# Relative scores as full-array matmuls with block-diagonal weights, and identity products ahead of the score matmuls

## The chip, the cores and the metric

The kernel runs on one core of a Trainium2 chip. The time is the device time of one execution in microseconds (us), and the number compared is the median of several runs. The core's engines run side by side and are joined by semaphores: TensorE (matmuls, results into the eight PSUM banks), VectorE, ScalarE, GpSimd, and SyncE (SP), which issues most of the transfers.

## The reference, cut to what matters

Two layers, each an attention-like part and a mixture of experts, on 16 sequences of 256 tokens with 128 features. The change lies in the attention of layer 1: 16 heads of 8 dimensions, rotary queries and keys, a relative-position term and a causal mask.

```python
q = shape(x @ w_q.T); k = shape(x @ w_k.T); v = shape(x @ w_v.T)
q = rope(q) / sqrt(8); k = rope(k)
scores = jnp.einsum('bhqd,bhkd->bhqk', q, k)
rel_idx = jnp.clip(pos[None, :] - pos[:, None], -32, 32) + 32
rel = rel_emb[rel_idx]
scores = scores + jnp.einsum('bhqd,qkd->bhqk', q, rel)
scores = jnp.where(causal, scores, -1e18)
attn = softmax(scores)
ctx = attn @ v + jnp.einsum('bhqk,qkd->bhqd', attn, rel)
out = ctx.reshape(...) @ w_o.T
```

Beyond a distance of 32 the relative vector is the same for all keys, so only a band around the diagonal needs its own bias.

## The kernel before

The work runs in stages: layer 0's scan and its experts, then layer 1's projections, its attention, its routing, its experts. The attention stage takes the sequences two at a time, as pairs 0 to 7 (`pair`, L2178). A pair has 32 combinations of sequence and head. They lie four to a group of partitions: queries and keys are bf16 tables `QG` and `KG` of 128 partitions, in which rows 32a to 32a + 31 hold one of four heads, and the free axis holds eight groups `g` of 256 queries.

Each pair has two rounds over the same 24 PSUM banks of scores, which are written one after another into a ring of five banks (`RING = 5`). Round 1 writes the scores and VectorE takes row maxima from them (L1457). Round 2 writes them again with the maxima folded into the queries, and ScalarE takes exponentials (L1011), which land transposed as `PT`. A round has six parts of four banks (`scores`, L1998; the parts are numbered 0 to 5 here). For each of the four banks TensorE waits until the ring's bank is free (`bank_free`, L1991: five banks earlier, VectorE's reduction in round 1 or ScalarE's exponential in round 2 must be done), and writes its scores: two matmuls of 256 columns (L2013, parts 0, 1, 3, 4) or four of 128 (L2018, parts 2 and 5). The four banks use four different groups of 32 rows of the array. Behind the four banks' scores come their bias matmuls (`add_bias`, L2036): 32x32 identity blocks that add the band of relative scores, 128 columns wide in parts 0, 1, 3, 4 and 256 in parts 2 and 5, and release the bank's reader.

The band itself comes from `relative_scores` (L1969), one pair ahead: eight groups `g` for pair i + 1 are computed in round 2 of pair i, and those of pair 0 beside layer 1's projections. A group takes 8 query positions x. For each x there are four matmuls (L1987), one for each of the four row groups a, each 32x32: the weights are a window of 32 columns of the table `GTB` (128 partitions, rows 32a of it hold the same relative vectors), the moving operand is 64 or 56 queries, 32 elements apart, and the output goes to every eighth word of one bank, in the partitions of a. Groups 0 to 3 have 64 columns, groups 4 to 7 have 56. VectorE turns each group into two bf16 tables (`bias_out`, L1447 and L1449), which `add_bias` reads.

In round 2 the order on TensorE is: group 0, part 0, group 1, part 1, the projection of an earlier pair (`project`, L2108, from pair 2 on), group 2, part 2, group 3, part 3, group 4, part 4, groups 5 and 6, part 5, group 7. In round 1 the weighted values (L2068, L2072) and the weighted relative vectors (L2097) of the pair before lie between the parts. Pair 7 computes no groups; its round 2 is mixed with the first work of the routing (`last_round`).

`GTB` is made by VectorE in the first turn of layer 0's experts (up to L1404, which raises `s_tb`). GpSimd between its work for layer 0's scan and the residual of layer 0's experts (L768, L772) fills `ACC` with zeros and `VT` with ones (L756, L758) and waits for the gates. SP stores the projections' parts from the buffers `HI`, `LO` and `VT` (L549, L551), waits for all stores (L563), loads the values and pair 1's queries and keys, then eleven tables for the routing and the last part (L637), and then moves pair 0's maxima (L573), for which round 2 waits.

All large buffers are regions of one SBUF tensor (`arena`), laid out by hand and reused between stages.

Of the kernel before, what the change touches and what calls it, by code (L numbers as in the profile page):

```python
# [17 lines left out]
BF16 = mybir.dt.bfloat16  # L18
# [5 lines left out]
P = 128  # L24
B, S, D = 16, 256, 128
TOK = B * S
NT = TOK // P
CH = 512
NC = TOK // CH
TPC = CH // P  # L30
# [14 lines left out]
BLK = S // REL  # L45
BX = 2 * REL - 1
BQ = 2 * REL
BG = 8
PQ = S + P
PX = PQ + REL  # L50
# [31 lines left out]
def build(nc, A, out):  # L82
    ctx = ExitStack()
    with ctx:
# [99 lines left out]
        R = Region(dense_base)  # L184
        RT_1 = R.take(2 * CH).rearrange("p (s n) -> p s n", s=2)
        RT_2 = R.take(2 * CH).rearrange("p (s n) -> p s n", s=2)
        assert R.at <= scan_end

        before_attention = max(scan_end, moe0_end)
# [27 lines left out]
        ropes = R.take(4 * S).rearrange("p (w t) -> p w t", w=4)  # L217
        rel0 = R.take(1)
        relv = R.take(HD)
        QR = R.take(2 * CH).rearrange("p (s n) -> p s n", s=2)  # L220
        KR = R.take(2 * CH).rearrange("p (s n) -> p s n", s=2)
        HI = R.take(2 * QS * CH, BF16).rearrange("p (s w n) -> p s w n", s=QS, w=2)
        LO = R.take(2 * QS * CH, BF16).rearrange("p (s w n) -> p s w n", s=QS, w=2)
        VT = R.take(QS * TPC * H * VW).rearrange("p (s t n) -> p s t n", s=QS, t=TPC)


        R = Region(attn_end)
# [13 lines left out]
        below = R.take(P)  # L241
        restart = R.take(NE)
        reach = R.take(E * KT).rearrange("p (e k) -> p e k", e=E)
        rows0 = R.take(NT * RW)
        W1S = R.take(W1W)
        cmp, cmpd = [arena[:, R.at + k * LIST * E:R.at + (k + 1) * LIST * E] for k in range(2)]
# [114 lines left out]
        s_cr = sem("s_cr")  # L361
        s_tab = sem("s_tab")
        s_tb = sem("s_tb")
        s_in = [sem("s_in0"), sem("s_in1")]
        s_vin = sem("s_vin")
        s_gen = sem("s_gen")
# [342 lines left out]
        def _(pool):  # L709
# [46 lines left out]
            nc.gpsimd.memset(ACC[:, :, :], 0.0).then_inc(s_zero, 1)  # L756
            pool.wait_ge(s_zero, 1)
            nc.gpsimd.memset(VT[:, :, :, :], 1.0).then_inc(s_vt, 1)  # L758
            pool.wait_ge(s_gl1, 16)


# [92 lines left out]
        def _(act):  # L854
# [166 lines left out]
            def rows_out(c):  # L1021
                act.wait_ge(s_back, c + 1)
                for k in range(2):
                    nc.scalar.copy(ROWS[k][:, c * TPC:(c + 1) * TPC, 0:D],
                                   back_bank(c)[:, :].rearrange("p (t d) -> p t d", t=TPC)).then_inc(s_rows, 1)

            exponentials(0)
            def deviations(n, lo, hi):
                act.wait_ge(s_mv, 3 * NC + hi)
# [789 lines left out]
        def _(pe):  # L1819
# [149 lines left out]
            def relative_scores(i, k, g):  # L1969

                if g == 0:
                    pe.wait_ge(s_in[k], (i + 2 - k) * 16)
                if g >= 2:
                    pe.wait_ge(s_bl, i * BG + g - 1)
                elif not isinstance(i, int) or i > 1:
                    pe.wait_ge(s_re, i * 4 - 5 + g)
                elif i == 1:
                    pe.wait_ge(s_bl, BG - 1 + g)
                kind = g // 4
                out = bank[5 + g % 2][:, :].rearrange("p (g b x) -> p g b x", g=PH, x=8)[:, :, 0:BLK - kind, :]  # L1980
                queries = QG[k][:, :, :].rearrange("p g (b q) -> p g b q", q=REL)[:, :, kind:BLK, :]
                for x in range(8):
                    q = g % 4 * 8 + x
                    first = BX - 32 * kind - q
                    for a in range(4):
                        rows = slice(32 * a, 32 * a + 32)
                        ins = mm(out[rows, :, :, x], GTB[rows, first:first + 32], queries[rows, :, :, q],  # L1987
                                 start=True, stop=True, skip_group_check=True)
                ins.then_inc(s_gen, 1)

            def bank_free(i, rnd, r):  # L1991

                before = 48 * i + 24 * (rnd - 1) + r - RING
                if before >= 0:
                    turn, last = before // 24, before % 24
                    pe.wait_ge(s_ex if turn % 2 else s_mx, turn // 2 * 24 + last + 1)

            def scores(i, rnd, k, part):  # L1998

                half, part = part // 3, part % 3  # L2000
                first = HALF * half + 4 * part
                for r in range(first, first + 4):
                    bank_free(i, rnd, r)
                    if r == 0 and rnd == 2:
                        pe.wait_ge(s_mr, i * 32 + 16)
                    if r == HALF and rnd == 2:
                        pe.wait_ge(s_mr, i * 32 + 32)
                    rows = slice(32 * (r % 4), 32 * (r % 4) + 32)
                    dst = ring(i, rnd, r)
                    if part < 2:  # L2010
                        for x in range(2):
                            g = 4 * half + 2 * part + x
                            mm(dst[:, x * S:(x + 1) * S], KG[k][rows, g, 0:P], QG[k][rows, g, :],  # L2013
                               start=(x == 0), stop=False, skip_group_check=True)
                    else:
                        for x in range(4):
                            g = 4 * half + x
                            mm(dst[:, x * P:(x + 1) * P], KG[k][rows, g, P:S], QG[k][rows, g, P:S],  # L2018
                               start=(x == 0), stop=False, skip_group_check=True)
                if first == 0:  # L2020
                    pe.wait_ge(s_bh if rnd == 1 else s_bl, (i + 1) * BG)
                for r in range(first, first + 4):
                    add_bias(i, rnd, r, BH[k], rnd == 1, s_r1)
                    if rnd == 2:
                        add_bias(i, rnd, r, BL[k], True, s_r2)
# [183 lines left out]
            for c in range(NC):  # L2209
# [2 lines left out]
                    third_transposes(c + 2)  # L2212
                if c == 4:
                    pe.wait_ge(s_tab, 16 * 7)
                    pe.wait_ge(s_tb, 1)
                if c >= 4:
                    for g in range(2 * c - 8, 2 * c - 6):
                        relative_scores(0, 0, g)
# [286 lines left out]
```

## Time and profile before

| | |
|---|---|
| runs | 854.05, 857.74 and 858.89 us, median 857.74 |
| profiled execution | span 855.0 us from first to last instruction; the page gives no other time for it |
| TensorE busy, weight loads | 779.9 us (91%), 544.8 us (64%) |
| VectorE, ScalarE, GpSimd busy | 582.9 us (68%), 374.3 us (44%), 261.3 us (31%) |
| L1987 (relative scores), matmuls | 63.9 us busy, 2,048 instructions |
| L2013 and L2018 (scores), matmuls | 58.5 us busy, 512; 27.9 us busy, 512 |
| L2036 (bias), matmuls | 2,304 instructions |

Matmuls overlap in the array, so the busy time of a line is the union of its instructions and no sum of durations. The clock that the profile gives for a stretch is the mean of what was granted to TensorE, 1.00 being 2.4 GHz and 0.50 being 1.2 GHz.

### The profile page before, as it was taken

The numbers are of one execution on the slowest core, as the hardware profiler recorded it, in microseconds if no ns is written. First come the engines' busy times: TensorE is split into PE (matmuls) and PEld (weight loads), VectorE is DVE, ScalarE is ACT, GpSimd is POOL, SyncE is SP. The second block draws the span as 40 slices with busy tenths as digits, with TensorE's granted clock in tenths as the row PEclk, the third lists the DMA queues.
The fourth block names the chain that finished last, engine by engine and source line by source line (L and its number), as shares of the span: only waits on it lengthen the run. The fifth ranks groups of instructions, "written<-read, shape, count | busy, mean of one in ns | idle before, by whom it ended". The sixth has DMA issues, their size and how long they took to land.

```text
span 855.0 us, 26029 instructions
## 1 busy us (share of the span) xinstructions
PE 779.9 (91%) x10367; PEld 544.8 (64%) x10367; DVE 582.9 (68%) x1640; ACT 374.3 (44%) x731; POOL 261.3 (31%) x258
## 2 busy tenths in 40 slices
PE   5689899999989988999999999988899789999996
PEld 4477556666655545556565566554566679899986
DVE  8487786666687996868788799887554823333315
ACT  3674121222237414364463654746665334445430
POOL 2590000000086530001211112113677524544540
PEclk9797999999998975869887799788999989999999
DMA  7710131427502973233413334322231448888838
GB/s 213 275 51 1 43 133 49 145 71 244 165 1 67 290 216 98 67 62 93 115 30 108 71 88 112 62 46 67 59 99 54 149 125 252 241 237 256 241 111 271
DMA packets 106752, 108.48 MB, mean 127 GB/s; under 512 B 48540, under 2 KB 92524, under 8 KB 105692
## 3 DMA queue, kind: packets, MB, share of 16 engines
q1 hardware_dynamic: 102332, 98.18, 39.5%
q0 software_dynamic: 4320, 8.89, 3.0%
q8 instruction: 73, 1.20, 0.6%
q14 instruction: 27, 0.22, 0.1%
HBM read 82.51 MB, written 44.45 MB: 148 GB/s over the span
## 4 chain that ended last, share of the span: by engine, by line
PE 61%; DVE 16%; DMA 6%; ACT 5%; issue 5%; POOL 4%; SPq 2%; POOLq 0%; DVEq 0%; ACTq 0%
PE bank L2328 7%; PE bank L2338 7%; DVE sb_arena L1457 6%; PE bank L1919 6%; PE bank L1930 6%; PE bank L1931 5%; PE bank L2068 4%; PE bank L1987 4%; PE bank L2013 3%; PE bank L2036 3%; ACT sb_arena L1011 2%; PE bank L2072 2%; PE bank L2248 2%; PE bank L2018 2%; PE bank L2258 2%
## 5 line engine op out<-in xcount | busy, mean ns | idle before, releaser
L1457 DVE TRANSPOSE_TENSOR_REDUCE sb_arena<-bank 128x16 f32<-128x512 f32 x192 | 120.3, 684 | 20.1 <-PE bank L2036 19.0
L1011 ACT ACTIVATE sb_arena<-bank 128x512 f32<-128x512 f32 x192 | 102.0, 628 | 47.8 <-PE bank L2036 47.8
L1102 ACT ACTIVATE sb_arena<-bank,sb_arena 128x256 f32<-128x256 f32 (+1 forms) x160 | 62.2, 448 | 84.7 <-PE bank L2328 84.1
L937 ACT ACTIVATE sb_arena<-bank 128x512 f32<-128x512 f32 x64 | 38.2, 597 | 138.0 <-PE bank L1931 138.0
L842 POOL DMA_INDIRECT expert_results<-sb_arena x71 | 68.1, 960 | 83.9 <-DVE sb_arena L1777 59.7
L1919 PEld LDWEIGHTS bank<-sb_arena 128*128 128x128 f32 x512 | 66.8, 193 | 40.1 <-issue 27.4
L1919 PE MATMUL bank<-sb_arena 128*128 128x128 f32 x512 | 69.5, 279 | 9.0 <-DVE sb_arena L1283 9.0
L1283 DVE TENSOR_TENSOR sb_arena<-sb_arena,bank 128x512 f32<-128x512 f32 x64 | 43.7, 684 | 45.3 <-ACT sb_arena L937 45.2
L2328 PE MATMUL bank<-sb_arena 128*128 128x256 f32 (+1 forms) x320 | 71.0, 366 | 2.5 <-DMA sb_arena<-in_w 1.4
L1347 DVE SCALAR_TENSOR_TENSOR sb_arena<-bank,sb_arena 128x128 f32<-128x128 f32 x256 | 71.6, 343 | 2.0 <-PE bank L1919 1.9
L834 POOL DMA_INDIRECT dispatched_rows<-sb_arena x64 | 63.7, 996 | 22.5 <-issue 17.7
L2338 PE MATMUL bank<-sb_arena 128*128 128x128 f32 x568 | 69.8, 275 | 0.0
L1930 PE MATMUL bank<-sb_arena 128*128 128x512 f32 x128 | 67.4, 609 | 0.0
L2338 PEld LDWEIGHTS bank<-sb_arena 128*128 128x128 f32 x568 | 66.6, 192 | 0.7
L1931 PE MATMUL bank<-sb_arena 128*128 128x512 f32 x128 | 65.9, 597 | 0.0
L2013 PE MATMUL bank<-sb_arena 32*128 32x256 bf16 x512 | 58.5, 307 | 7.2 <-DMA sb_arena<-sb_arena 3.1
L1987 PE MATMUL bank<-sb_arena 32*32 32x56 bf16 (+1 forms) x2048 | 63.9, 275 | 1.1 <-DMA sb_arena<-k_parts 1.0
L768 POOL TENSOR_TENSOR sb_TMP<-sb_arena,sb_GATE 128x256 f32<-128x256 f32 x16 | 11.3, 730 | 173.7 <-DVE sb_arena L1347 173.7
L2328 PEld LDWEIGHTS bank<-sb_arena 128*128 128x128 f32 x320 | 54.5, 194 | 9.2 <-DVE sb_arena L1767 1.7
L1447 DVE CAST sb_arena<-bank 128x512 bf16<-128x512 f32 x64 | 43.6, 681 | 21.4 <-PE bank L1987 20.7
L1987 PEld LDWEIGHTS bank<-sb_arena 32*32 32x32 bf16 x2048 | 52.0, 108 | 7.7 <-issue 3.5
L2068 PE MATMUL bank<-sb_arena 128*9 128x256 f32 x512 | 49.2, 457 | 0.3 <-issue 0.3
(286 smaller groups left out, 1333.4 us busy)
## 6 DMA issues: line engine op xcount, KB each, us to landing
sb_arena<-in_w SPq DMA_DIRECT2D x40, 578.0 KB, 5.1
dispatched_rows<-in_padding SPq DMA_DIRECT2D x8, 2064.0 KB, 9.8
sb_arena<-q_parts SPq DMA_DIRECT2D x8, 512.0 KB, 5.9
sb_arena<-k_parts SPq DMA_DIRECT2D x8, 512.0 KB, 7.1
context_rel<-sb_arena SPq DMA_DIRECT2D x256, 8.0 KB
sb_arena<-expert_results SPq DMA_DIRECT2D x16, 256.0 KB, 6.1
sb_arena<-dispatched_rows SPq DMA_DIRECT2D x31, 129.0 KB, 2.3
q_parts<-sb_arena SPq DMA_DIRECT2D x24, 128.0 KB, 3.1
```

Source lines behind the costliest of these rows:

```text
L842: nc.gpsimd.indirect_dma_start(yD[:, :], bass.IndirectOffsetOnAxis(ap=rid[:, k, r:r + 1], axis=0), YS[:, k, r, :], None).then_inc(s_yo[k], 16)
L1011: nc.scalar.activation(dst, src, ACT.Exp).then_inc(s_ex, 1)
L1347: ins = v.scalar_tensor_tensor(out=ACC[:, T, :], in0=src[:, t * D:(t + 1) * D], scalar=wstep[:, (j // NC) % 2, T:T + 1], in1=ACC[:, T, :], ...
L1457: v.tensor_reduce(dst.rearrange("p h b -> p (h b)"), ring(i, 1, r)[:, :].rearrange("p (b c) -> p b c", c=32), AX, ALU.max, apply_transpose ...
L1919: ins = mm(bank[4 + j % 4][:, t * D:(t + 1) * D], HM0[:, j % 2, t * P:(t + 1) * P], W0[:, k, 2 * F0:3 * F0], start=True, stop=True)
L1930: mm(bank[j % 2][:, :], W0[:, k, 0:F0], chunk(hT, c), start=True, stop=True)
L1931: mm(bank[2 + j % 2][:, :], W0[:, k, F0:2 * F0], chunk(hT, c), start=True, stop=True).then_inc(s_up[0], 1)
L1987: ins = mm(out[rows, :, :, x], GTB[rows, first:first + 32], queries[rows, :, :, q], start=True, stop=True, skip_group_check=True)
L2013: mm(dst[:, x * S:(x + 1) * S], KG[k][rows, g, 0:P], QG[k][rows, g, :], start=(x == 0), stop=False, skip_group_check=True)
L2068: mm(bank[5 + w % 2][32 * j:32 * j + VW, g * S:(g + 1) * S], VS[:, 2 * s, h, :], PT[:, 2 * h + s, 0:S // UN, :], start=True, stop=False, s ...
L2328: ins = mm(bank[2 * (k % 2) + b // 2][:, b % 2 * GT:b % 2 * GT + n * P], W1[:, k, b * P:(b + 1) * P], XT[:, k % 2, 0:n * P], start=True, s ...
L2338: ins = mm(bank[6 + k % 2][:, r * D:(r + 1) * D], HMT[:, k % 2, b, r * P:(r + 1) * P], W1[:, k, I1 + b * D:I1 + (b + 1) * D], start=(b == ...
```

## The change

A table `windows` of 64 matrices of 128x128 in bf16 is made once. Matrix m has on its diagonal, four times, the 32x32 window of `GTB` that begins at column m, and zeros elsewhere. GpSimd makes it: a memset, then, behind `s_tb`, four copies with a sliding window as input, 32 partitions each. With it `relative_scores` issues one 128x128 matmul for each x in place of four of 32x32; moving columns and output columns stay. The wait of TensorE for `s_tb` becomes one for the four copies.

A new function `keep_clock` issues n matmuls of 128x128 weights (`identb`, the bf16 identity) on 256 columns (the fp32 identity read as bf16) into the bank that the next score matmuls then overwrite. `scores` calls it for each bank, behind the bank's wait and ahead of the bank's score matmuls: n is 2 in both rounds of pair 0, 1 in parts 2 to 5 of round 2 of the other pairs, and otherwise 0.

Room for the table is found in the region that `HI`, `LO`, `VT`, `QR` and `KR` had; these move to a place that `PT` uses later, so ScalarE waits for all stores of the projections ahead of its first exponential.

```diff
+SL = BX + REL + 1
...
+        projections_end = R.at
+        R = Region(RT_end)
+        VT = R.take(QS * TPC * H * VW).rearrange("p (s t n) -> p s t n", s=QS, t=TPC)
         QR = R.take(2 * CH).rearrange("p (s n) -> p s n", s=2)
         KR = R.take(2 * CH).rearrange("p (s n) -> p s n", s=2)
         HI = R.take(2 * QS * CH, BF16).rearrange("p (s w n) -> p s w n", s=QS, w=2)
         LO = R.take(2 * QS * CH, BF16).rearrange("p (s w n) -> p s w n", s=QS, w=2)
-        VT = R.take(QS * TPC * H * VW).rearrange("p (s t n) -> p s t n", s=QS, t=TPC)
+        assert R.at <= early
...
+        windows = arena[:, R.at:R.at + BQ * P // 2].bitcast(BF16).rearrange("p (m x) -> p m x", x=P)
+        assert BQ * P // 2 <= NT * RW
...
             nc.gpsimd.memset(VT[:, :, :, :], 1.0).then_inc(s_vt, 1)
+            nc.gpsimd.memset(windows[:, :, :], 0.0).then_inc(s_win0, 1)
+            pool.wait_ge(s_win0, 1)
+            pool.wait_ge(s_tb, 1)
+            for a in range(4):
+                rows = GTB[REL * a:REL * a + REL, 0:REL]
+                sliding = bass.AP(rows.tensor, rows.offset, [list(rows.ap[0]), [1, BQ], [1, REL]])
+                nc.gpsimd.tensor_copy(windows[REL * a:REL * a + REL, :, REL * a:REL * a + REL], sliding
+                                      ).then_inc(s_win, 1)
+                pool.wait_ge(s_win, a + 1)
             pool.wait_ge(s_gl1, 16)
...
+            for k in range(QS):
+                act.wait_ge(s_qst[k], 16 * QD * len(range(k, NC, QS)))
             exponentials(0)
...
                     first = BX - 32 * kind - q
-                    for a in range(4):
-                        rows = slice(32 * a, 32 * a + 32)
-                        ins = mm(out[rows, :, :, x], GTB[rows, first:first + 32], queries[rows, :, :, q],
-                                 start=True, stop=True, skip_group_check=True)
+                    ins = mm(out[:, :, :, x], windows[:, first, :], queries[:, :, :, q],
+                             start=True, stop=True, skip_group_check=True)
                 ins.then_inc(s_gen, 1)
...
+            def keep_clock(dst, n):
+
+                for _ in range(n):
+                    mm(dst[:, 0:2 * P], identb[:, :], ident[:, :].bitcast(BF16), start=True, stop=True,
+                       skip_group_check=True)
+
             def scores(i, rnd, k, part):
 
+                fills = (2 if i == 0 else 0) if rnd == 1 else (2 if i == 0 else 1 if part >= 2 else 0)
                 half, part = part // 3, part % 3
...
                     dst = ring(i, rnd, r)
+                    keep_clock(dst, fills)
                     if part < 2:
...
-                    pe.wait_ge(s_tb, 1)
+                    pe.wait_ge(s_win, 4)
```

## Rows read from the trace of the kernel before

**Rows 1.** The page: granted clock in 40 slices, and the chain's engines.

```profile
PEclk9797999999998975869887799788999989999999
...
PE 61%; DVE 16%; DMA 6%; ACT 5%; issue 5%; POOL 4%; SPq 2%; POOLq 0%; DVEq 0%; ACTq 0%
```

**Rows 2.** Table of stretches, by pair: us, busy times by engine, clock, DMA.

```profile
308.00:341.00 33.00, 26.63 (x540) 13.23 (x543) 25.50 (x44) 9.82 (x19) 3.81 (x4) 0.55 0.43 124
478.80:513.00 34.20, 32.81 (x954) 20.27 (x949) 28.61 (x55) 18.08 (x33) 5.71 (x5) 0.85 0.35 85
513.00:545.00 32.00, 30.75 (x950) 19.78 (x945) 28.51 (x55) 17.99 (x33) 5.71 (x5) 0.93 0.38 91
```

**Rows 3.** Table of stretches inside pair 3.

```profile
433.00:443.00 10.00, 9.54 (x345) 6.25 (x315) 8.97 (x22) 8.51 (x17) 1.09 (x1) 1.00 0.26 46
443.00:448.00 5.00, 5.00 (x152) 3.37 (x147) 4.03 (x7) 4.24 (x8) 1.04 (x1) 0.65 0.19 19
```

**Rows 4.** Chain of waits, 395 to 445 us: start, us, what ended last.

```profile
430.49 2.52 DVE sb_arena L1457 x4
...
436.54 0.97 PE bank L1987 x32
...
438.25 1.58 ACT sb_arena L1011 x3
...
443.00 1.61 PE bank L1987 x64
```

**Rows 5.** Chain of waits, 410 to 418.5 us.

```profile
411.66 0.82 PE bank L1987 x31
...
414.15 0.97 PE bank L2068 x8
...
417.70 0.43 PE bank L2068 x8
```

**Rows 6.** ScalarE in order of time, 430 to 449 us.

```profile
442.97 2.20 ACT L1011 ACTIVATE sb_arena<-bank 128x512 f32<-128x512 f32 x4 [0.23 <-PE bank L2036]
445.93 2.09 ACT L1011 ACTIVATE sb_arena<-bank 128x512 f32<-128x512 f32 x4 [0.76 <-PE bank L2036]
```

**Rows 7.** The page: costliest groups, full weight loads.

```profile
L1919 PEld LDWEIGHTS bank<-sb_arena 128*128 128x128 f32 x512 | 66.8, 193 | 40.1 <-issue 27.4
```

**Rows 8.** Weight loads in order of time, 433 to 443 us: start, us, idle before.

```profile
434.55 0.32 PEld L2013 LDWEIGHTS bank<-sb_arena 32*128 32x128 bf16 x8 [0.21 <-issue]
435.08 0.20 PEld L2036 LDWEIGHTS bank<-sb_arena,sb_identb 32*32 32x32 bf16 x32 [0.21 <-issue]
...
436.46 0.76 PEld L1987 LDWEIGHTS bank<-sb_arena 32*32 32x32 bf16 x32
...
437.80 0.24 PEld L2036 LDWEIGHTS bank<-sb_arena,sb_identb 32*32 32x32 bf16 x32
...
439.88 0.11 PEld L2013 LDWEIGHTS bank<-sb_arena 32*128 32x128 bf16 x2 [0.38 <-ACT sb_arena L1011]
440.20 0.20 PEld L2036 LDWEIGHTS bank<-sb_arena,sb_identb 32*32 32x32 bf16 x32 [0.21 <-issue]
440.31 0.84 PEld L1987 LDWEIGHTS bank<-sb_arena 32*32 32x32 bf16 x32
...
442.62 0.20 PEld L2036 LDWEIGHTS bank<-sb_arena,sb_identb 32*32 32x32 bf16 x32 [0.21 <-issue]
```

**Rows 9.** Chain of waits, 308 to 346 us.

```profile
324.86 4.12 DMA sb_arena<-sb_arena
```

**Rows 10.** ScalarE in order of time, 329 to 347 us, pair 0.

```profile
330.12 2.07 ACT L1011 ACTIVATE sb_arena<-bank 128x512 f32<-128x512 f32 x4 [20.75 <-PE bank L2036]
...
343.88 2.10 ACT L1011 ACTIVATE sb_arena<-bank 128x512 f32<-128x512 f32 x4 [0.77 <-PE bank L2036]
```

**Rows 11.** ScalarE in order of time, 568 to 590 us, pair 7.

```profile
578.44 2.08 ACT L1011 ACTIVATE sb_arena<-bank 128x512 f32<-128x512 f32 x4 [2.55 <-PE bank L2036]
```

**Rows 12.** The page: costliest groups, GpSimd.

```profile
L768 POOL TENSOR_TENSOR sb_TMP<-sb_arena,sb_GATE 128x256 f32<-128x256 f32 x16 | 11.3, 730 | 173.7 <-DVE sb_arena L1347 173.7
```

More of the change, by code:

```diff
@@ L186, in build @@
         RT_2 = R.take(2 * CH).rearrange("p (s n) -> p s n", s=2)
+        RT_end = R.at
         assert R.at <= scan_end
@@ L243, in build @@
         reach = R.take(E * KT).rearrange("p (e k) -> p e k", e=E)
+        assert R.at >= projections_end
+        windows = arena[:, R.at:R.at + BQ * P // 2].bitcast(BF16).rearrange("p (m x) -> p m x", x=P)
+        assert BQ * P // 2 <= NT * RW
         rows0 = R.take(NT * RW)
@@ L363, in build @@
         s_tb = sem("s_tb")
+        s_win0 = sem("s_win0")
+        s_win = sem("s_win")
         s_in = [sem("s_in0"), sem("s_in1")]
```

## The prediction

> **What bounds the kernel now.** I read the page first: TensorE carries 61% of the chain that ended last, and its granted clock has digits below 9 mostly in the middle of the span, slices 13 to 30 [rows 1]. The lines of the diff run there, in the attention of layer 1. So the second view is the table of stretches. Pair 0 (two sequences) ran at a mean clock of 0.55; pairs 1 to 5 lie between 341 and 513 us, the last of them 34.2 us at 0.85; pair 6, at 0.93, took 32.0 us [rows 2]. Such a mean mixes the two levels, 1.2 and 2.4 GHz: inside pair 3 the stretch 433 to 443 us stands at 1.00, the next five at 0.65 [rows 3].
>
> Third, the chain of waits through one pair. Round 1 (row maxima) is VectorE's after its second part: four reductions, 2.52 us a part [rows 4]. Its beginning is TensorE's: eight of the weighted values L2068 take 0.97 us at half clock, 0.43 at full [rows 5]. Round 2 (exponentials) alternates between ScalarE and TensorE: three exponentials (1.58 us, so 0.53 each), then the last bank's scores and the bias. The L1987 groups lie between. One is on the chain in part 2 (0.97 us), a double one in part 5 (1.61 us); in parts 3 and 4 ScalarE ends last and hides them [rows 4]. Part 5 lasts 2.96 us from exponential to exponential [rows 6]; the others are taken below from bias to bias.
>
> **The relative scores.** 32 matmuls of 32x32 become 8 of 128x128 with the same moving columns. What paces a group? One of 64 columns took 0.97 us at full clock, a double one of 56 columns 1.61 us there, which is 0.80 for one [rows 4]; a single one of 56 columns took 0.82 us at half clock [rows 5]. The clock, which doubles L2068, doesn't touch them. With 0.10 us off for the change of tiling behind a group (below), one query column x costs (0.97 - 0.10)/8 = 0.109 us for 64 columns and (1.61 - 0.10)/16 = 0.094 for 56: 0.015 us for 8 columns, 1.8 ns a column, and 64 x 1.8 ns is all of the 0.11. Columns pace the group, not the number of instructions; the four tiles already run side by side. The output (every eighth word of a bank) and the moving operand (every 32nd element) keep their steps, so I take 0.11 and 0.094 us for a dense matmul: 0.88 and 0.76 us a group, no gain. Bounds: above, 0.19 us a matmul, the mean of a full fp32 weight load [rows 7]; below, half of 0.11, were the tiles partly in turn (0.45 us a group). The Trainium skill has rules on both sides. "PSUM — Partial Sum Buffer", section Specifications (TRN2), says that a non-contiguous output slows matmuls, which would hold for a dense one too; no run here shows a dense one. "TensorE: Matmul & The Clock Gate", section Back-to-back issue gap, puts matmuls of up to 64 columns at about 25 ns, by which a group would be an estimated 0.2 us and the sum would end near 858 us.
>
> **The identity products.** 208 matmuls of 256 columns, 128x128: two ahead of each bank's scores in both rounds of pair 0 (96), one in parts 2 to 5 of round 2 of pairs 1 to 7 (112). Each stands behind the bank's wait and ahead of its scores, so it can't use the time in which TensorE waits for that bank. The dear part is the tiling. Where weight loads go from one tile shape to another, they stand idle for 0.21 us though they wait for nothing: at 434.55 (L1987 to L2013), 435.08 and 440.20 (L2013 to L2036). Where the shape stays, L2036 to L1987 at 440.31, there is no gap [rows 8]. One bank's two score matmuls, 256 columns each, and the change behind them took 439.88 to 440.20, 0.32 us: 0.11 for each matmul leaves 0.10 for the change. "TensorEngine Tiling (Array Packing)", Key Properties, has this as a rule, that a change of tiling mode drains TensorE, and it speaks against the change; the gaps agree with it, and without a drain the sum would be that of the first rival.
>
> A fill is 128x128, scores are 32x128. So a bank with one fill costs 0.11 + 0.10 + 2 x 0.11 + 0.10 = 0.53 us, four 2.12 us. Without fills four banks share the array and take 0.53 us together (434.55 to 435.08), or follow the exponentials one by one. Bounds of a filled bank: 0.33 (no drain) and 0.86 (half clock, all streams doubled, 0.20 for the changes).
>
> A steady pair's round 2, from the first weight load of one bias (L2036) to the next, now [rows 8] and then:
> - Part 2: 437.80 - 435.08 = 2.72 now. Then 1.28 to the group (1.38 until 436.46, less the change behind the projection, since both are 128x128 now) + 0.88 + 2.12 = 4.28: +1.56.
> - Part 3: 440.20 - 437.80 = 2.40 now. Then 0.40 (the 256-column bias must leave the array ahead of the dense group, a new change) + 0.88 + 2.12 = 3.40: +1.00.
> - Part 4: 442.62 - 440.20 = 2.42 now. Then 0.30 (128-column bias and change) + 0.76 + 2.12 = 3.18: +0.76.
> - Part 5: 2.96 now [rows 6]. Then 0.30 + 1.52 + 2.12 = 3.94: +0.98.
> That is 4.3 us a pair, 26 for pairs 1 to 6. What is late in these parts is then TensorE; ScalarE, 2.1 us for four exponentials, waits, and VectorE, which turns each group into bias, gains slack.
>
> Pair 0: a bank costs 0.22 + 0.10 + 0.22 + 0.10 = 0.64, four 2.56. In round 1 that equals VectorE's 0.63 a bank, and round 2 can't start before a load that lands at 328.98 [rows 9]: nothing, 1 us if the cover is gone. Round 2: part 0 has 2.56 for 0.53, +2.0. Parts 1 to 5 become 3.74, 3.74, 3.84, 3.62 and 4.38, 19.3 us, where they take 343.88 - 330.12 = 13.8 now [rows 10]: +5.5. Together +7.5.
> Pair 7 has no groups. Its parts 2 and 3 follow TensorE (ScalarE idle for 2.55 us ahead of part 2 [rows 11]) and get 2.12 - 0.53 = 1.5 each: +3. Parts 4 and 5 have other work of ScalarE between: 0 (bound +1.5).
>
> **The clock.** If fills and dense groups hold it at 2.4 GHz, the slow turns of the rounds go. Pairs 1 to 5 take 513.0 - 341.0 = 172.0 us; five like pair 6 would take 160.0 [rows 2]: -12, and -1 for pairs 6 and 7. Next late there is VectorE at 2.52 us a part.
>
> **Small edits.** The table costs GpSimd a memset of 8,192 elements and four copies of 2,048 a partition. By L768, 0.73 us for 256 elements, they are 47 us at the very most, and GpSimd stands idle for 173.7 us ahead of the L768 rows [rows 12]; the copies wait for VectorE's L1404, behind the first of four turns of the experts' loop, L768 for the last. Queued behind them are only the gates' wait and L768: nothing. ScalarE's new wait for all stores, with only exponentials queued behind it, is one that SP already makes ahead of the load that lands at 328.98 [rows 9], and the first exponential comes after that, at 330.12: nothing. If stores were late, both would be. The moved buffers change no instruction; TensorE's wait for the table in place of L1404 comes after L768: nothing. A few changes of tiling between projections and the first groups go (under 1 us).
>
> **Sum.** +26 + 7.5 + 3 - 13 = +23.5. The page gives the profiled execution a span of 855.0 us and no longer time; the runs lie at 854.05 to 858.89, median 857.74, so I take 2.7 us around the span: 857.7 + 23.5 = 881 us. Own range 868 to 893 (a filled bank at 0.42 to 0.62 us).
>
> **Rivals.**
> - Faster: the clock repays more than the fills cost. Place: TensorE's waits for ScalarE in parts 3 and 4 (0.38 us ahead of the load at 439.88 [rows 8]). If the change between a fill and the scores is hidden, a bank costs 0.33 us, less than an exponential's 0.53, and fills cost 0.44 only in parts 2 and 5: 5 us for six pairs, 2 in pair 0. It decides from a bank price under about 0.40. 857.7 - 13 + 7 = 852; with shorter groups 848. "TensorE: Matmul & The Clock Gate", Part 1, says in general that activity releases the clock. For it: pair 6 is the shortest. Against it: the 0.21 us gaps.
> - Groups shrink to 0.45 us, drains as above. Parts cost 1.1 + 0.6 + 0.4 + 0.2 = 2.3 us a pair, 14; pair 0 4.5, pair 7 3: +8.5, 866 us. Against it: 0.82 at half clock beside 0.80 at full.
> - The change doesn't do what it says, and the clock falls as before. No -13: 894 us, 900 with fills at 1.2 GHz. For it: in the stretch at 0.65 TensorE's record is already full, 5.00 of 5.00 us [rows 3].
>
> **Chances.** Forecast 0.50, faster 0.27, groups shrink 0.13, clock falls 0.10. The range 846 to 895 leaves out about a third of the first rival and two thirds of the last, 0.16. From about 0.5%, 4.3 us, a run can be told from no change: below 853.4 lies most of the first rival, 0.25; between, its rest and a little of the second, 0.08; above, 0.67.
>
> **What would show it.** Afterwards: 512 relative matmuls in groups of 0.88 us; gaps of 0.2 us in the weight loads on both sides of each fill; exponentials in parts 2 to 5 of round 2 spaced 3.2 to 4.4 us, ScalarE waiting 0.9 us or more at each part; a clock of 1.00 from pair 1 on. Exponentials still 2.3 us apart in parts 3 and 4 would prove the drain wrong, groups under 0.6 us the column rate, stretches at 0.5 around the turn of the rounds the clock term; a time under 860 us would mean that the fills cost less than half of what I charge.

## The result and the profile after

The changed kernel is slower: a median of 933.6 us (928.9 to 938.4) against 858.3 us for the kernel before, a ratio of 1.089 with a 95% interval of 1.085 to 1.093. The prediction said 881 us, 846 to 895: the direction was right, the size a third of what came, and the time lies outside the range. The profiled execution has a span of 933.0 us, 78.0 us more than before; 12.3 of these lie ahead of the attention, 59 in pairs 0 to 6, the rest behind. Each ratio, here and below, is to executions of the kernel before made beside that kernel, without the few of either that lay over 1.5 per cent above the fastest of their kernel.

The page and the table of stretches of the changed kernel come first. They answer [rows 1 to 3]. (Lines of the new file are 19 to 27 higher than before: the relative scores are L2006, the identity products L2020, the score matmuls L2040 and L2045, the bias L2063, VectorE's maxima L1478, ScalarE's exponentials L1030.)

```profile
PEclk9786999999978955969796887979599989999999
...
PE 68%; DVE 16%; DMA 5%; issue 4%; POOL 4%; ACT 2%; SPq 1%; POOLq 0%; DVEq 0%; ACTq 0%
```

In the table the columns are the stretch, its length, the busy time of PE, PEld, DVE, ACT and POOL with their counts, the mean granted clock, the DMA share and GB/s. The first row is pair 0, the second pairs 1 to 6, the last three lie in round 2 of pair 3.

```profile
323.00:380.00 57.00, 56.62 (x594) 23.53 (x582) 27.01 (x45) 13.95 (x25) 3.26 (x4) 0.58 0.24 67
380.00:623.00 243.00, 238.21 (x4576) 139.27 (x4572) 170.03 (x320) 108.92 (x193) 31.47 (x29) 0.82 0.30 70
477.00:484.00 7.00, 6.83 (x150) 4.72 (x147) 5.67 (x17) 4.22 (x9) 0.00 (x0) 1.00 0.29 57
487.30:491.90 4.60, 4.60 (x57) 1.81 (x54) 1.38 (x2) 2.15 (x4) 0.96 (x1) 0.50 0.25 22
491.90:497.50 5.60, 5.60 (x73) 3.46 (x70) 3.08 (x5) 2.19 (x4) 1.03 (x1) 0.50 0.24 55
```

TensorE's share of the chain went up from 61% to 68%. Pair 0 took 57 us; pairs 1 to 6 took 243.0 us at a mean clock of 0.82, where the kernel before took 205.0 at 0.86. The products were meant to keep the clock up, and it fell further: counted from the records of the granted clock, the kernel before spent 157 us of the span at 1.2 GHz, the changed one 236. Of the 80 us more, 43 lie in pairs 0 to 6, 24 ahead of the attention, where no identity product stands, and 13 from pair 7 on. In pair 3 it falls in part 4 of round 2 and stays low in part 5 while TensorE's record is full: 4.60 of 4.60 us and 5.60 of 5.60 us, both at 0.50. (The profile models where matmuls end, so a full record doesn't say that the array never paused.)

The chain of waits through round 2 of pair 3 answers [rows 4]: start, us, what ended last.

```profile
479.27 0.30 PE bank L2063 x26
479.57 1.09 PE bank L2135 x8
480.66 0.89 PE bank L2006 x8
481.55 0.11 PE bank L2020
481.66 0.33 PE bank L2045 x4
481.98 0.21 PE bank L2020
482.20 0.33 PE bank L2045 x4
...
483.61 0.41 PE bank L2063 x14
...
487.02 0.30 PE bank L2063 x26
487.32 0.87 PE bank L2006 x8
488.19 0.21 PE bank L2020
488.40 0.53 PE bank L2040 x2
488.94 0.33 PE bank L2020
...
491.52 0.41 PE bank L2063 x29
491.93 1.67 PE bank L2006 x16
...
496.92 0.62 PE bank L2063 x18
```

ScalarE's exponentials, which stood on this chain before [rows 4], are gone from it. A bank with its product costs 0.54 us at full clock (481.66 to 482.20) and 0.86 at half clock (488.40 to 489.26, 0.53 for the scores and 0.33 for the next bank's product). A group of relative scores of 64 columns takes 0.89 us at full clock (480.66), one of 56 columns 0.87 at half clock (487.32). In pair 0, with two products a bank, the same view shows 1.08 us for a bank, where the prediction had 0.64:

```profile
331.05 0.54 PE bank L2040 x2
331.58 0.54 PE bank L2020 x2
```

One loss ahead of the attention can be seen by itself. These are rows of GpSimd and VectorE in order of time, and then the durations of VectorE's eight TENSOR_SCALAR on the tile `XN`, minimum, median and maximum in ns, all of the changed kernel:

```profile
64.92 8.92 DVE L1192 TENSOR_SCALAR sb_XN<-sb_X,sb_MV,sb_RSTD 128x128 f32<-128x128 f32 x4
66.69 7.07 POOL L769 MEMSET sb_arena<- 128x8192 bf16 x1
67.08 6.77 DVE L1309 TENSOR_TENSOR sb_arena<-sb_arena 128x64 f32<-128x64 f32 x1
...
L1192 DVE TENSOR_SCALAR sb_XN<-sb_X,sb_MV,sb_RSTD x8: 334/337/7019, 58.6 to 66.8; 128x128 f32<-128x128 f32 x8
```

While GpSimd zeroes the windows (L769, 7.07 us), one TENSOR_SCALAR of VectorE takes 7.02 us in place of 0.33. TensorE's transposes ahead of layer 0's gates wait for it, so all that follows starts some 6 us later.

### The profile page after: what moved, and what is told of

Same layout as the page of the kernel before. It is cut to its first block, busy times and chain, and to the rows that moved or that the text cites. A ratio compares the mean times of both kernels' runs of the same rounds, so it can differ in the third digit from the quotient of the medians.

```text
span 933.0 us, 23381 instructions
## 1 busy us (share of the span) xinstructions
PE 864.9 (93%) x9039; PEld 577.3 (62%) x9039; DVE 588.4 (63%) x1640; ACT 374.4 (40%) x731; POOL 275.8 (30%) x263
## 4 chain that ended last, share of the span: by engine, by line
PE 68%; DVE 16%; DMA 5%; issue 4%; POOL 4%; ACT 2%; SPq 1%; POOLq 0%; DVEq 0%; ACTq 0%
DVE sb_arena L1478 7%; PE bank L2355 6%; PE bank L2365 6%; PE bank L2040 6%; PE bank L2020 5%; PE bank L1951 5%; PE bank L1940 5%; PE bank L1952 5%; PE bank L2006 5%; PE bank L2095 4%; PE bank L2045 4%; PE bank L2063 3%; PE bank L2099 2%; PE bank L2275 2%; PE bank L2285 2%
## 5 line engine op out<-in xcount | busy, mean ns | idle before, releaser
L1478 DVE TRANSPOSE_TENSOR_REDUCE sb_arena<-bank 128x16 f32<-128x512 f32 x192 | 120.2, 684 | 30.3 <-PE bank L2063 29.4
L1030 ACT ACTIVATE sb_arena<-bank 128x512 f32<-128x512 f32 x192 | 101.6, 622 | 86.1 <-PE bank L2063 86.0
L2040 PE MATMUL bank<-sb_arena 32*128 32x256 bf16 x512 | 75.3, 309 | 1.2 <-DVE sb_arena L1478 0.2
L2020 PE MATMUL bank<-sb_ident,sb_identb 128*128 128x256 bf16 x208 | 63.5, 350 | 1.1 <-DVE sb_arena L1458 0.8
L2006 PE MATMUL bank<-sb_arena 128*128 128x56 bf16 (+1 forms) x512 | 61.8, 282 | 2.9 <-DMA sb_arena<-k_parts 2.9
L2006 PEld LDWEIGHTS bank<-sb_arena 128*128 128x128 bf16 x512 | 49.7, 118 | 11.6 <-issue 10.7
L2095 PE MATMUL bank<-sb_arena 128*9 128x256 f32 x512 | 52.3, 483 | 0.3 <-issue 0.3
```

The lines of the kernel that those rows point to most:

```text
L1030: nc.scalar.activation(dst, src, ACT.Exp).then_inc(s_ex, 1)
L1478: v.tensor_reduce(dst.rearrange("p h b -> p (h b)"), ring(i, 1, r)[:, :].rearrange("p (b c) -> p b c", c=32), AX, ALU.max, apply_transpose ...
L2006: ins = mm(out[:, :, :, x], windows[:, first, :], queries[:, :, :, q], start=True, stop=True, skip_group_check=True)
L2020: mm(dst[:, 0:2 * P], identb[:, :], ident[:, :].bitcast(BF16), start=True, stop=True, skip_group_check=True)
L2095: mm(bank[5 + w % 2][32 * j:32 * j + VW, g * S:(g + 1) * S], VS[:, 2 * s, h, :], PT[:, 2 * h + s, 0:S // UN, :], start=True, stop=False, s ...
```

## The experiments

The table gathers them; each is told below it. "Runs" says how often the identity products of a part come in a run, and how many are in it: the changed kernel has four runs of one, ahead of each of the four banks (twice as many in pair 0). The stretch is from the first reduction of pair 1 to the first of pair 7; "half clock" is the time at 1.2 GHz in the whole profiled execution, counted from the records of the granted clock; 62 to 100 us of it lie ahead of pair 0 and from pair 7 on.

| kernel | relative scores | runs x products | time, us | ratio to before (95%) | pairs 1 to 6, us | clock there | half clock, us |
|---|---|---|---|---|---|---|---|
| before | 32x32 | none | 858.3 | 1 | 205.0 | 0.86 | 157 |
| changed | dense | 4 x 1 | 933.6 | 1.0889 (1.0845 to 1.0933) | 243.0 | 0.82 | 236 |
| e1_dense | dense | none | 858.8 | 0.9998 (0.9962 to 1.0035) | 201.9 | 0.86 | 161 |
| e2_fills | 32x32 | 4 x 1 | 938.3 | 1.095 (1.0906 to 1.0995) | 250.8 | 0.79 | 253 |
| e6_rows | dense | 4 x 1, on 32 rows | 873.3 | 1.0204 (1.0141 to 1.0266) | 210.3 | 0.86 | 173 |
| e7_pair0 | dense | 4 x 2, pair 0 alone | 885.1 | 1.0314 (1.0252 to 1.0376) | 203.4 | 0.87 | 186 |
| e5_front | dense | 1 x 4 | 853.9 | 0.9963 (0.9933 to 0.9993) | 195.2 | 0.99 | 86 |
| e9_front_late | dense | 1 x 4 | 848.5 | 0.9911 (0.987 to 0.9951) | 193.8 | 1.00 | 82 |
| e10_front_old | 32x32 | 1 x 4 | 851.1 | 0.9921 (0.9887 to 0.9955) | 194.5 | 1.00 | 76 |
| e15_not_pair0 | 32x32 | 1 x 4, not in pair 0 | 849.6 | 0.9914 (0.9878 to 0.995) | 200.9 | 0.97 | 110 |
| e11_front_one | dense | 1 x 1 | 855.4 | 0.995 (0.9906 to 0.9995) | 195.8 | 0.95 | 122 |
| e14_two_of_one | dense | 2 x 1 | 865.7 | 1.0099 (1.0058 to 1.014) | 203.8 | 0.95 | 128 |
| e12_two_runs | dense | 2 x 2 | 861.8 | 1.0049 (1.002 to 1.0077) | 199.7 | 0.99 | 92 |
| e13_four_of_two | dense | 4 x 2 | 918.6 | 1.0721 (1.0655 to 1.0786) | 232.0 | 1.00 | 78 |

Two kernels differ from e1_dense in the zeroing of the windows alone (e4_dense_words, e8_late), one from the changed kernel (e3_words).

**Which part of the change costs the time.** e1_dense has no identity products, e2_fills nothing else.

```diff
-                fills = (2 if i == 0 else 0) if rnd == 1 else (2 if i == 0 else 1 if part >= 2 else 0)
+                fills = 0
```

> The changed kernel with the number of identity products set to 0 everywhere; the block-diagonal windows and the 128x128 relative-bias products stay. Theory A (the identity products cost the time, by taking apart the four score products of a bank group and by the half-clock time that follows): the groups cost what they cost before, so the time is that of the kernel before plus the stall of VectorE beside GpSimd's zeroing of the windows (6 to 8 us): 864 to 868 us, and the half-clock time is again about 157 us. Rival B (the 128x128 relative products bring the clock down, since all 128 rows now hold weights): half-clock time stays near 236 us and the time is 890 to 915 us.

> The kernel before with the identity products alone (the same count in the same places), the 32x32 relative products and no windows. Theory A: nearly all of the added time is here: 933.6 less the 6 to 8 us of the zeroing, 924 to 928 us, with some 230 us of half clock. Rival B: 875 to 885 us, the price of the identity products at full clock (some 4.3 us for a pair) without the longer half-clock time.

e1_dense took 858.8 us, the kernel before within its interval; e2_fills took 938.3. The identity products are the whole loss, and the dense relative scores neither bring the clock down (0.86 in the six pairs, as before) nor cost anything that can be told from noise. Theory A stands, except that the zeroing's stall can't be found in e1_dense's time: its attention starts 7.3 us later, its six pairs are 3 us shorter. In e2_fills the attention starts 6.4 us later without any zeroing, so several us of such shifts belong to the single execution. That e2_fills isn't faster than the changed kernel was not expected; the intervals of the two overlap, so which is slower stays open. Beside 32x32 groups each part has one more change of the tile shape, between the groups and the first product, which may cost what the missing zeroing saves; no run shows it.

The chain of e1_dense through the same parts of pair 3 shows what the products stand in:

```profile
440.02 0.36 PE bank L2045 x16
...
440.77 1.60 ACT sb_arena L1030 x3
442.37 0.05 issue
442.42 0.39 PE bank L2040 x2
```

Without products, the 16 score matmuls of four banks in part 2 are through in 0.36 us, because they use four different groups of rows at once. In the changed kernel the four matmuls of one bank take 0.33 us, and those of the next bank stand behind them and behind a product: 2.06 us from 481.55 to 483.61, of which the four products' own columns are 0.44.

**The zeroing of the windows.** e3_words writes the same bytes as 32-bit words, e4_dense_words does so without products, e8_late also waits with it.

```diff
+            pool.wait_ge(s_acc[0], 4)      # e8_late alone
-            nc.gpsimd.memset(windows[:, :, :], 0.0)
+            nc.gpsimd.memset(windows[:, :, :].rearrange("p m x -> p (m x)").bitcast(F32), 0.0)
```

> The changed kernel with the windows zeroed as 128x4096 32-bit words in place of 128x8192 16-bit ones. Theory A: the zeroing takes 3.5 us in place of 7.07 and VectorE's 128x64 product beside it waits half as long or not at all; the attention starts 3.5 to 6.5 us earlier: 927 to 930 us. Rival C (VectorE's long operation has another cause, and the start of the attention doesn't follow it): 933 us.

> No identity products and the windows zeroed by 32-bit words. Theory A: 858 to 864 us, the kernel before within one per cent. Rival B: 885 to 910 us.

> No identity products; the windows are zeroed by 32-bit words, and only once VectorE has four tiles of the first expert done, where it has idle time. The stall of VectorE ahead of the gates (3.4 us in e4_dense_words, which moved everything behind it by 2.7 us) should go: 853 to 856 us, faster than the kernel before by 0.2 to 0.6 per cent. Rival: VectorE waits as long here, or the expert loop passes the wait on: 857 us or more.

They took 934.7 us (ratio 1.0878, 1.0815 to 1.094), 857.1 us (1.001, 0.9988 to 1.0032) and 855.1 us (0.9973, 0.9939 to 1.0008). VectorE's TENSOR_SCALAR (the durations) and GpSimd's zeroing in e4_dense_words:

```profile
65.51 3.66 POOL L769 MEMSET sb_arena<- 128x4096 f32 x1
...
L1192 DVE TENSOR_SCALAR sb_XN<-sb_X,sb_MV,sb_RSTD x8: 333/339/3607, 57.4 to 65.6; 128x128 f32<-128x128 f32 x8
```

And VectorE in e8_late, whose zeroing starts at 94.12 us:

```profile
63.65 2.23 DVE L1193 TENSOR_SCALAR sb_XN<-sb_X,sb_MV,sb_RSTD 128x128 f32<-128x128 f32 x4
65.81 0.21 DVE L1310 TENSOR_TENSOR sb_arena<-sb_arena 128x64 f32<-128x64 f32 x1
```

The stall is as long as the zeroing (7.02 beside 7.07, 3.61 beside 3.66) and is back at 1.66, as in the kernel before, where the zeroing of the windows stands elsewhere (e8_late), so its cause is shown. In the profiled executions the attention then starts in the same order, 7.3, 3.6 and 0.6 us later than before (e1_dense, e4_dense_words, e8_late). What the stall costs in the end isn't shown: the time of e3_words didn't follow (the rival's 933 was nearer; its attention started 7.3 us earlier than the changed kernel's, but pair 0 then lay at a clock of 0.51 and took 60.2 us in place of 57), and the intervals of e1_dense, e4_dense_words and e8_late overlap. The trace of before had the effect already, though no row of mine showed it: the same instruction beside the 1.54 us zeroing that was always there, in the kernel before.

```profile
L1171 DVE TENSOR_SCALAR sb_XN<-sb_X,sb_MV,sb_RSTD x8: 329/336/1666, 57.1 to 65.3; 128x128 f32<-128x128 f32 x8
```

The Trainium skill has the rule, in "SBUF — State Buffer", section Who interferes with whom: VectorE in its two-port modes and GpSimd take turns at one pair of ports for a whole instruction. The trace agrees that one waits for the whole of the other, with 7.02 us beside a zeroing of 7.07; in which mode the VectorE instruction ran it doesn't show.

**How much pair 0 has of it.** e7_pair0 keeps the products of pair 0 alone (`fills = 2 if i == 0 else 0`).

> The changed kernel with identity products in pair 0 alone (two ahead of each bank, as there). If the price of each pair is its own (theory A): e1_dense and the 21 us that pair 0 grew by, 876 to 882 us, pairs 1 to 7 as in e1_dense. Rival E (slower work in one pair leaves the clock low for the next ones): above 886 us.

885.1 us, a little above what was expected; the later pairs took 203.4 us, as in e1_dense, so the price is each pair's own. In this execution pair 0 lay wholly at half clock, with TensorE's record full:

```profile
320.40:380.90 60.50, 60.50 (x582) 24.10 (x578) 26.88 (x45) 13.94 (x25) 3.27 (x4) 0.50 0.22 63
```

**Placement against shape against columns.** e5_front issues the same products in one run ahead of a part's first bank. e6_rows leaves them where they are, but on the 32 rows of the score matmuls that follow, so that the tile shape never changes.

```diff
-                    keep_clock(dst, fills)
+                    keep_clock(dst, 4 * fills if r == first else 0)     # e5_front
```

```diff
-                    mm(dst[:, 0:2 * P], identb[:, :], ident[:, :].bitcast(BF16), ...)
+                    mm(dst[:, 0:2 * P], identb[rows, :], ident[rows, :].bitcast(BF16), ...)     # e6_rows
```

> The changed kernel with the same number of identity products, but all of a part's (four, or eight in pair 0) ahead of its first bank, so that the tile shape changes once in and once out for a part and the four score products of the banks follow one another again. Theory A (the price is the changes of the tile shape and the lost overlap of the four row groups; the products' own columns are the smaller part): a part pays about 0.45 us of columns and 0.2 us of changes at full clock in place of 1.0 to 1.6 us more, a pair some 2 us in place of 6.4; 875 to 892 us, half-clock time 170 to 200 us. Rival D (an identity product costs its columns and what it delays, wherever it stands): 925 to 938 us.

> The changed kernel with the same number of identity products in the same places and with the same 256 columns, but each on 32 rows, those of the score products that follow it, so that the tile shape never changes and the four row groups overlap. Theory A: the products cost next to nothing, 858 to 870 us, with 150 to 175 us of half clock. Rival D: 64 products of 0.11 us more in the path of each pair with their half-clock share: 885 us or more, up to 933 us.

Both expectations of e5_front were too slow: 853.9 us, under the kernel before. The page's clock row and TensorE in order of time, part 2 of pair 3:

```profile
PEclk9695999999998997999999999988999999999999
...
439.32 0.62 PE L2020 MATMUL bank<-sb_ident,sb_identb 128*128 128x256 bf16 x4
439.87 0.43 PE L2045 MATMUL bank<-sb_arena 32*128 32x128 bf16 x16
```

A run of four takes 0.55 us until the scores start, and the 16 score matmuls are together again. And the clock, which the same number of products between the banks didn't hold, now holds: 0.99 in the six pairs, 86 us at half clock in place of 236. e6_rows took 873.3 us, between the two expectations (858 to 870, and 885 or more). Its chain in part 2:

```profile
448.96 0.21 PE bank L2020
449.17 0.06 PE bank L2045
449.23 0.06 PE bank L2020
449.28 0.07 PE bank L2045 x2
...
449.78 0.40 PE bank L2063 x14
```

Products and scores overlap there, 0.82 us from 448.96 to 449.78 in place of 2.06: the serial banks come from products of another shape than the scores. Whether it is the change of shape that keeps them apart, or only that such a product needs all four row groups, no run separates. Yet the clock is that of e1_dense, 0.86, so products on 32 rows hold nothing; they add 14.5 us to e1_dense and give nothing for it.

**Whether the runs need the dense groups, and the best version.** e9_front_late joins e5_front and e8_late; e10_front_old puts the runs into the kernel before, whose 32x32 groups stay; e15_not_pair0 is e10_front_old without products in pair 0 (`fills = 0 if i == 0 or rnd == 1 or part < 2 else 1`).

> e5_front (a part's identity products in one run ahead of its first bank) with the windows zeroed as in e8_late. If the two gains stand beside each other (853.87 less the 2 to 4 us by which e8_late lies under e1_dense): 849 to 852 us, faster than the kernel before by 0.7 to 1.1 per cent. Rival: the earlier start of the attention is taken up by its first loads and nothing is left of it: 853 to 855 us.

> The kernel before, its 32x32 relative products kept and no windows, with the identity products in one run ahead of each part as in e5_front. Theory F (the runs of full-array products hold the clock by themselves): 80 to 110 us of half clock and 846 to 855 us. Rival G (the clock of e5_front needs the 128x128 relative products too): 140 us of half clock or more and 858 to 870 us.

> e10_front_old without identity products in pair 0 (one run of four ahead of each part of the second round of pairs 1 to 7, and in the later parts of it only). In e10_front_old pair 0 took 36.8 us, in the kernel before 35.6, though it ran at half clock there. If the runs in pair 0 are only a price: 847 to 851 us. If the later pairs hold the clock because pair 0 handed it over: 853 to 858 us.

They took 848.5, 851.1 and 849.6 us, all three faster than the kernel before by 0.8 to 0.9 per cent, a small gain that is clear of noise (the intervals end at 0.995 and 0.9955); among themselves they can't be told apart. The runs hold the clock by themselves (theory F). e15_not_pair0 is as fast as expected if pair 0's products are only a price, but its profiled execution had half clock in pairs 2 and 4, so it shows no gain over e10_front_old either. e9_front_late's six pairs:

```profile
351.40:545.20 193.80, 185.62 (x4600) 124.14 (x4601) 171.36 (x322) 109.22 (x193) 31.98 (x29) 1.00 0.35 84
```

They take 11 us less than the 205.0 of the kernel before, at 1.00.

**What holds the clock: how many products, or how they stand.** e11_front_one has one product ahead of a part (`fills if r == first`), e12_two_runs two runs of two (`2 * fills if r % 2 == 0`), e14_two_of_one two of one, e13_four_of_two doubles the changed kernel's (`2 * fills` at each bank).

> e5_front with one identity product ahead of each part in place of four (two in place of eight in pair 0): as many changes of the tile shape as in e5_front, a quarter of the columns. Theory F (the columns of a run hold the clock): the clock falls again as in e1_dense, 140 to 165 us of half clock, 857 to 864 us. Rival H (one product of full shape is enough, or the order of the work about it is what counts): under 105 us of half clock, 848 to 855 us.

> The changed kernel with the same number of identity products in two runs of two for a part (ahead of its first and of its third bank). Theory A (each change of shape among the banks costs 0.2 us of drain and takes the four row groups apart): by the rows of e1_dense, e5_front and the changed kernel a part at full clock takes 0.8 us (one run of four), 2.1 us (four runs of one), so about 1.3 us here; 865 to 890 us with 110 to 200 us of half clock. Rival D: what counts is only whether the clock holds: 850 to 858 us with under 110 us, or 925 to 935 us.

> Two runs of one identity product for a part (ahead of its first and third bank; of two in pair 0): half the products of e12_two_runs with as many changes of shape. Theory J: fewer columns than in e12_two_runs, so more half clock than its 92 us, and as it has more columns than e11_front_one less than its 122: 92 to 125 us, 857 to 862 us. Theory K: more changes of shape than in e11_front_one, so more half clock than there: 140 to 200 us, 868 to 895 us.

> The changed kernel with twice the identity products in the same places: four runs of two for a part (four ahead of each bank in pair 0). Theory J (the clock fell because the products bring too few full-array columns): the clock holds as in e12_two_runs, under 115 us of half clock, and the price is that of the path at full clock: a part of 0.22 + 4 x 0.33 + 3 x 0.33, some 2.5 us against 1.2 in e12_two_runs, so 861.8 + about 5 us in each of six pairs + about 18 in pair 0: 900 to 915 us. Theory K (the clock falls where the four row groups are taken apart four times in a part, whatever the columns): over 200 us of half clock and 945 to 975 us.

e13_four_of_two decides against theory K: it takes the row groups apart as often as the changed kernel, with 208 products more, and is faster, 918.6 us (theory J gave 900 to 915), with 78 us of half clock, none of it in pairs 0 to 6. Its table of stretches (pair 0, then pairs 1 to 6) and its chain in round 2 of pair 3:

```profile
319.00:369.00 50.00, 49.81 (x678) 29.47 (x682) 26.90 (x45) 13.95 (x25) 3.17 (x4) 1.00 0.26 74
369.00:601.00 232.00, 223.12 (x4692) 137.23 (x4688) 169.79 (x321) 108.90 (x193) 31.85 (x29) 1.00 0.32 73
```

```profile
465.13 0.22 PE bank L2020 x2
465.35 0.33 PE bank L2045 x4
465.67 0.33 PE bank L2020 x2
466.00 0.32 PE bank L2045 x4
...
467.62 0.40 PE bank L2063 x14
...
471.47 0.30 PE bank L2063 x26
471.77 0.87 PE bank L2006 x8
...
475.12 0.30 PE bank L2063 x26
...
479.57 0.36 PE bank L2063 x11
```

Part 2 takes 2.49 us from the first product to the bias, as expected; a second product adds 0.11 us to a bank, 0.65 us in all (465.35 to 466.00). So the banks' being taken apart four times in a part doesn't by itself bring the clock down, and it isn't cheap where the clock holds. e12_two_runs lies between, at 0.99: 861.8 us, a little under the expected 865; the range had reckoned with a fall of the clock that didn't come. e11_front_one, with 122 us of half clock, fits neither theory F (140 or more) nor H (under 105): one product holds the clock in part. In pairs 1 to 6 it had 20 us of half clock where the kernel before had 58; in pair 0 it had 34, and the kernel before 35. e14_two_of_one, with 128 us and 865.7 us, lies between what theory J and theory K gave and doesn't decide; in pairs 1 to 6 it had 19 us, no less than e11_front_one with half the products.

How the clock follows from the products stays open, so theory J isn't shown either. Their number alone doesn't order the kernels: one run of one (0.95) and two runs of one (0.95) held it better than four runs of one (0.82), which are more products; four in one run or in two runs of two held it, four runs of one did not. Four runs also make the scores of single banks follow one another, with more gaps at the changes of shape. Four runs of two have both and held the clock, so neither is enough by itself; how the two act together with the number of products no run separates.

## Why the prediction was wrong, step by step

- **The dense groups: right.** Predicted 0.88 us (64 columns) and 0.76 (56), no gain; measured 0.89 (0.97 behind a 256-column bias, 484.01 to 484.98) and 0.83 (1.67 for the double one), 512 matmuls, and a single one of 56 columns took 0.87 us at half clock and 0.87 at full (471.77 in e13_four_of_two). The time of e1_dense is that of the kernel before. The rival of shrinking groups is out.
- **The price of a bank and of a part: right at full clock.** Predicted 0.53 us, measured 0.54. From bias to bias, part 2 took 483.61 - 479.27 = 4.34 us (predicted 4.28) and part 3 took 487.02 - 483.61 = 3.41 (predicted 3.40). Parts 4 and 5 took 4.50 and 5.40 in place of 3.18 and 3.94, and there the clock was at 0.50. In e13_four_of_two, at 1.00, they took 3.65 and 4.45; less four second products of 0.11 us, that is 3.21 and 4.01 beside the predicted 3.18 and 3.94. The bound of 0.86 for a bank was met exactly, as the price of a fallen clock.
- **The clock: wrong, and this step made the miss.** The sum took -13 us for a clock held at 2.4 GHz by the products and the dense groups. It was low for longer than before, 236 us in place of 157, so the term had the wrong sign. What that cost can be estimated from e13_four_of_two, whose clock held: its 232.0 us for six pairs, less 96 second products of 0.11 us, would be 221 where the changed kernel took 243; its 50 us for pair 0, less another 96 of 0.11 us, would be 39 where it took 57. That is 22 and 18 us. By its own terms the prediction had 205 + 26 - 12 = 219 us for the six pairs and 43 for pair 0, so it was short there by 24 and 14, of 53 us in all; most of the rest is the later start of the attention and pair 7 (below). The rows that spoke against the step were on the table: the stretch of pair 3 at 0.65 in which TensorE's record was full [rows 3], so a busy record alone had not held the clock there. I gave that rival a chance of 0.10 and priced it only at the clock of before. e6_rows (13.50 of 13.50 us in pair 3), e7_pair0 and the changed kernel show the same, full records at 0.50.
- **Pair 0: priced at the wrong clock.** Predicted +7.5 us, measured 57 against 35.6. A bank with two products does cost 0.65 us at full clock (pair 3 of e13_four_of_two; predicted 0.64), and at a held clock the pair would be some +3.5 by the estimate above. But [rows 2] had pair 0 at 0.55, and the sum charged full-clock prices. At half clock a bank costs 1.08 us, more than VectorE's 0.63, so round 1, which the sum put at nothing, had no cover: from its first reduction to the end of its last it took 24.0 us in place of 17.0.
- **Pair 7: too small.** Predicted +3; its part of the attention grew by 8.5 us (623.1 to 670.2 for 551.4 to 590.0), at a clock that fell in round 2, and 2.2 of them came back behind it.
- **The small edits: wrong.** I put the zeroing at nothing because GpSimd had 173.7 us of idle time [rows 12]. GpSimd's idle time was not the question: VectorE waited for it, for 6.7 us more than its 0.33. The attention started 12.3 us later; what of it is the single execution's, no run tells.
- **The rivals.** "Faster" rested on products that hide under the exponentials; between the banks they couldn't: a bank cost 0.54 us, above that rival's limit of 0.40. In a run they do in part, and the time was then 849 to 854 us, within that rival's 848 to 852 for e9_front_late. "The clock falls as before" was the nearest, at 894 to 900 us, and still too low, as the clock fell for longer.

The Trainium skill's "TensorE: Matmul & The Clock Gate", Part 1, says that the low clock is the default and that activity releases it. The runs agree for runs of full-array products (1.00 in e9_front_late) and not for a busy record as such (0.50 beside 60.50 of 60.50 us in e7_pair0).

## What to carry to other kernels

In this kernel, filler matmuls for the clock belong in one run at a place where the tile shape changes anyway, not between matmuls that share the array by row groups: the same 208 products cost 75 us in one place and, by the ratios, gave 3 us (e5_front) or 7 (e10_front_old) in the other. A clock term in a forecast needs a row in which comparable work held the clock; that TensorE's record is full is no such row. An engine's idle time hides an instruction only if no other engine has to wait while it runs: look for the longest instance of each short instruction beside a long one of the neighbour.

## What the runs showed of the hardware that I had not expected

- TensorE stood at 1.2 GHz through 60.5 us in which its record, with modelled ends, had no gap (e7_pair0), with full-array products between 32-row matmuls; with twice the products in each run pair 0 ran at 1.00 (e13_four_of_two, which also doubled those of the other pairs).
- Products on 32 rows overlapped with the scores (0.82 us for what took 2.06) and left the clock at 0.86.
- A dense strided group of 56 columns took 0.87 us at half clock (the changed kernel) and 0.87 at full (e13_four_of_two).
- GpSimd zeroed 128x8192 16-bit elements in 7.07 us and the same bytes as 32-bit words in 3.66, and beside each, one VectorE instruction of 0.33 us lasted about as long (7.02 and 3.61).
